# Four seams of a transformer block on eight cores: an earlier transposition twice, an earlier gate chain, other stores at the end

## What was changed

Tile 0's last K unit moves from place 15 to place 13 of the first twenty, on all engines, and the transposition of tile 5 is issued in step 13 instead of 15. The last tile's third y quarter is computed and added in the round of the tile before it, and its transposition is issued after the first K unit of the next round instead of the second. The y stores of the last two tiles are issued by SyncE at the end of its program, with semaphores of their own. At the start VectorE does tile 0's gates before it applies tile 1's first norm.

```diff
--- before.py
+++ after.py
@@ -109,7 +109,7 @@
     "sf_c", "sf_un", "sf_v0", "sf_v1", "sf_v2", "sf_v3",
     "sf_k0", "sf_k1", "sf_k2", "sf_v4", "sf_v5", "sf_v6", "sf_v7",
     "st_c", "st_un0", "st_un1", "st_un2", "st_un3", "st_un4",
-    "st_q0", "st_q1", "st_o0", "st_o1", "st_y0", "st_y1",
+    "st_q0", "st_q1", "st_o0", "st_o1", "st_y0", "st_y1", "st_z0", "st_z1",
 
     "x_mm", "x_ev", "t_xn", "t_un", "t_k0", "t_k1", "t_k2", "ld_qt0", "ld_qt1", "ld_qt2", "ld_qt3",
     "t_p0", "t_p1", "t_p2", "t_p3", "t_p4", "t_r0", "t_r1", "t_r2",
@@ -251,6 +251,7 @@
         self.ld_c = (S.ld_c0, S.ld_c1)
         self.st_un = (S.st_un0, S.st_un1, S.st_un2, S.st_un3, S.st_un4)
         self.st_y = (S.st_y0, S.st_y1)
+        self.st_z = (S.st_z0, S.st_z1)
         self.st_q = (S.st_q0, S.st_q1)
         self.ld_qs = (S.ld_qs0, S.ld_qs1)
         self.ld_os = (S.ld_os0, S.ld_os1)
@@ -354,14 +355,18 @@
     return 4 * (R.NT - 4) + 4 * qd + (t - (R.NT - 4))
 
 
+KFIRST = [(t, qd) for qd in range(4) for t in range(G)]
+KFIRST.insert(13, KFIRST.pop(15))
+
+
 def k_order(t, qd):
 
-    return qd * G + t if t < G else 4 * t + qd
+    return KFIRST.index((t, qd)) if t < G else 4 * t + qd
 
 
 def k_unit(R, t, qd):
     if t < G:
-        return 4 * G + qd * G + t
+        return 4 * G + k_order(t, qd)
     if t < R.NT - 4:
         return 8 * t + qd
     return 8 * (R.NT - 4) + 4 * (t - (R.NT - 4)) + qd
@@ -709,7 +714,7 @@
             pe_ya(e, K, G + 1, 3)
         if j == 10:
             pe_gate_a(e, K, G + 2)
-        pe_k(e, K, R, j % G, j // G)
+        pe_k(e, K, R, *KFIRST[j])
     for t in range(G, R.NT):
         f = t + 2
         if G + 2 < f < R.NT:
@@ -718,7 +723,6 @@
         if f < R.NT - 1:
             pe_c(e, K, f, 5)
         if f == R.NT:
-            pe_ya(e, K, f - 1, 2)
             pe_ya(e, K, f - 1, 3)
         for qd in range(1, 4):
             pe_k(e, K, R, t, qd)
@@ -728,6 +732,8 @@
                 pe_c(e, K, f, 5)
             if f == R.NT - 1 and qd > 1:
                 pe_ya(e, K, f, qd - 2)
+            if f == R.NT - 1 and qd == 3:
+                pe_ya(e, K, f, 2)
         if t < R.NT - 4:
             pe_v(e, K, R, t, 0)
         if f < R.NT - 1:
@@ -1248,8 +1254,8 @@
     dve_ln1_stats(e, K, 0)
     dve_ln1_apply(e, K, 0)
     dve_ln1_stats(e, K, 1)
+    dve_gates_a(e, K, own, 0)
     dve_ln1_apply(e, K, 1)
-    dve_gates_a(e, K, own, 0)
     for f in range(G):
         for s in range(4):
             dve_y(e, K, R, f, s)
@@ -1280,7 +1286,7 @@
             dve_ln2_aggr(e, K, R, G + 1)
         if j == 5:
             dve_ln2_apply(e, K, R, G + 1)
-        dve_rope_k(e, K, R, j % G, j // G)
+        dve_rope_k(e, K, R, *KFIRST[j])
         if j == 10:
             dve_gates_a(e, K, own, G + 2)
     for t in range(G, R.NT):
@@ -1293,7 +1299,6 @@
                 dve_ln1_apply(e, K, f + 1)
         dve_rope_k(e, K, R, t, 0)
         if f == R.NT:
-            dve_y(e, K, R, f - 1, 2)
             dve_y(e, K, R, f - 1, 3)
             dve_ln2(e, K, R, f - 1)
         for qd in range(1, 4):
@@ -1302,6 +1307,8 @@
                 dve_y(e, K, R, f, qd - 1)
             if f == R.NT - 1 and qd > 1:
                 dve_y(e, K, R, f, qd - 2)
+            if f == R.NT - 1 and qd == 3:
+                dve_y(e, K, R, f, 2)
         if f < R.NT - 1:
             dve_y(e, K, R, f, 3)
             dve_ln2(e, K, R, f)
@@ -1624,7 +1631,7 @@
         if j == 9:
             act_c(e, K, R, G + 1, K.bank(5, 256, 384))
     for j in range(4 * G):
-        act_k(e, K, R, j % G, j // G)
+        act_k(e, K, R, *KFIRST[j])
         if j == 1:
             act_rstd(e, K, ln1(G + 2) - 1)
         if j == 2:
@@ -2153,13 +2160,10 @@
                 load_wo(e, K, R, 9 + h)
             if h == 7 and 1 <= i < R.NQ:
                 pool_oT(e, K, R, i)
-            if h % 2 == 0 and 0 <= i - 4 < R.NQ and i != R.NQ + 2:
+            if h % 2 == 0 and 0 <= i - 4 < R.NQ - 2:
                 pool_st_y(e, K, R, i - 4, h // 2)
-            if h == 7 and i == R.NQ + 1:
-                for s in range(4):
-                    pool_st_y(e, K, R, R.NQ - 2, s)
     for s in range(2):
-        e.wait_ge(K.st_y[s], 32 * R.NQ)
+        e.wait_ge(K.st_y[s], 32 * (R.NQ - 2))
 
 
 
@@ -2244,9 +2248,9 @@
     sp_x(e, K, R, G)
     for j in range(4 * G + 2):
         if j < 4 * G:
-            sp_k(e, K, j % G, j // G)
+            sp_k(e, K, *KFIRST[j])
         if j >= 2:
-            sp_st_k(e, K, (j - 2) % G, (j - 2) // G)
+            sp_st_k(e, K, *KFIRST[j - 2])
         if j == 1:
             st_c(e, K, R, G + 1)
         if j == 2:
@@ -2257,7 +2261,7 @@
             for dst, src in ((K.mc_sb, K.mcd), (K.sel_sb, K.seld),
                              (K.mwt_sb, K.mwtd), (K.mct_sb, K.mctd)):
                 e.dma_start(out=dst[:], in_=src[:]).then_inc(S.ld_cst, 16)
-        if j == 15:
+        if j == 13:
             sp_un(e, K, R, G)
         if j == 9:
             sp_x(e, K, R, G + 1)
@@ -2268,7 +2272,7 @@
             sp_xn(e, K, f + 1)
         for qd in range(4):
             sp_k(e, K, t, qd)
-            if f == R.NT and qd == 1:
+            if f == R.NT and qd == 0:
                 sp_un(e, K, R, f - 1)
                 sp_wq(e, K, R, 0)
                 sp_wq(e, K, R, 1)
@@ -2393,6 +2397,12 @@
     else:
         e.wait_ge(S.o_mm, 4 * (i - 1))
     e.dma_start(out=K.cu[i % 2], in_=K.cTd[i]).then_inc(K.ld_c[i % 2], 16)
+
+
+def sp_st_y(e, K, R, i, s):
+    e.wait_ge(K.S.y_add, 4 * (R.NT + i) + s + 1)
+    e.dma_start(out=K.yd[i][:, s * 512:(s + 1) * 512],
+                in_=y_place(K, R, 4 * i + s)[0]).then_inc(K.st_z[s % 2], 16)
 
 
 def sp_phase_b2(e, K, R):
@@ -2418,6 +2428,11 @@
                 sp_u(e, K, R, i - 2, h // 2 + 2)
             if h in (4, 6) and o1:
                 sp_u(e, K, R, i - 1, h // 2 - 2)
+    for i in (R.NQ - 2, R.NQ - 1):
+        for s in range(4):
+            sp_st_y(e, K, R, i, s)
+    for s in range(2):
+        e.wait_ge(K.st_z[s], 16 * 4)
 
 
 def each_role(e, K, program):
```

## The computation

```python
x = x + 0.5 * ffn(layernorm(x), gate_w, lora_A, lora_B)
x = x + attn(layernorm(x), wq, wk, wv, wo)
x = x + 0.5 * ffn(layernorm(x), gate_w, lora_A, lora_B)

# ffn: softmax over 8 experts, the top 2 renormalised, rank 16 each
probs = softmax(xf @ gate_w.T); w, sel = top_k(probs, 2); w = w / sum(w)
h = einsum('td,erd->ter', xf, lora_A)
out = einsum('ter,te,eor->to', h, combine, lora_B) * 2.0
# attn: 16 heads of 128, rotary q and k, causal window of 1024, softmax
valid = (k_pos > q_pos - 1024) & (k_pos <= q_pos)
out = softmax(where(valid, q @ k.T * 128**-0.5, min)) @ v @ wo
```

## Baseline

| what | value |
|---|---|
| time, 3 runs | 1522.63 us median (1510.63 to 1611.0) |
| the profiled execution | 1516.78 us; span of its slowest core, 6: 1514.9 us |
| spans of the eight cores | 1496.8 to 1514.9 us |
| granted TensorE clock, mean by core | 0.971 to 0.978 |
| busy: TensorE, VectorE, ScalarE, GpSimd | 92%, 62%, 43%, 26% of the span |
| chain that ended last, by engine | TensorE 48%, DMA 23%, SyncE's queue 8%, VectorE 7%, issue 7% |
| TensorE waits for VectorE's norms (L601) | 26.3 us in 8 waits, longest 11.4 |
| K and V units (L643) wait for a transposition | 8.1 us in 2 waits, longest 4.6 |

### One profiled run, no edit

How to read it: one execution, slowest core, us unless ns; L and a number is a source line. 1 busy time by engine, 2 the same in 40 slices (tenths; PEclk the granted TensorE clock), 3 DMA queues, 4 the chain that set the end, 5 groups by cost and what they waited for, 6 DMA issues and landing times.

```text
span 1514.9 us, 38107 instructions; the slowest of 8 cores (1496.8 to 1514.9 us)
## 1 busy us (share of the span) xinstructions
PE 1387.3 (92%) x12294; PEld 873.7 (58%) x12412; DVE 943.1 (62%) x1871; ACT 655.0 (43%) x1428; POOL 392.6 (26%) x773
## 2 busy tenths in 40 slices
PE   3789989999999999999999999968999999999993
PEld 2444434444444434799999989954555555555551
DVE  5742545654556541366778888864567787787853
ACT  2332112121121214355565656575565655666641
POOL 6010001212312212111114454461111333434321
PEclk9899999999999999999999999998999999999996
DMA  9999558999999659568999999999999999999962
GB/s 188 191 190 188 131 144 165 186 163 152 187 158 206 162 153 330 190 141 162 162 195 189 181 173 190 174 246 216 170 201 208 220 188 212 202 206 206 200 157 80
DMA packets 453961, 278.79 MB, mean 184 GB/s; under 512 B 377552, under 2 KB 409552, under 8 KB 451456
## 3 DMA queue, kind: packets, MB, share of 16 engines
q1 hardware_dynamic: 397584, 160.81, 58.7%
q0 software_dynamic: 53296, 112.82, 33.4%
q10 hardware_dynamic: 2880, 2.62, 0.6%
HBM read 156.52 MB, written 65.60 MB: 147 GB/s over the span
## 4 chain that ended last, share of the span: by engine, by line
PE 48%; DMA 23%; SPq 8%; DVE 7%; issue 7%; ACT 4%; POOL 1%; DVEq 0%; ACTq 0%; another core or an unknown queue 0%; POOLq 0%
PE ps_all L643 16%; PE ps_all L756 12%; DMA work<-work 10%; PE ps_all L924 7%; SPq L2168 7%; DMA y<-work 5%; DMA xu<-x_ext 4%; PE ps_all L810 4%; PE ps_all L846 4%; DMA kT_s<-work 3%; DVE stat L1087 2%; ACT work L1682 1%; PE ps_all L955 1%; PE ps_all L576 1%; PE ps_all L972 1%
## 5 line engine op out<-in xcount | busy, mean ns | idle before, releaser
L643 PE MATMUL ps_all<-w,work 128*128 128x512 bf16 x2254 | 513.4, 383 | 12.1 <-DMA work<-work 8.1
L643 PEld LDWEIGHTS ps_all<-w,work 128*128 128x128 bf16 x2304 | 225.3, 99 | 280.0 <-issue 20.6
L1353 DVE TENSOR_REDUCE nm<-ps_all 128x1 f32<-128x1024 f32 (+7 forms) x288 | 292.2, 1016 | 92.5 <-PE ps_all L821 74.8
L924 PE MATMUL ps_all<-w,work 128*128 128x512 bf16 x1091 | 289.7, 380 | 9.4 <-DVE work L1200 6.0
L1682 ACT ACTIVATE work<-ps_all,nm 128x1024 bf16<-128x1024 f32 (+7 forms) x226 | 216.4, 958 | 171.5 <-DVE nm L1353 125.5
L756 PE MATMUL ps_all<-work,w 128*128 128x128 bf16 x4608 | 279.5, 219 | 1.3 <-ACT work L1564 1.3
L756 PEld LDWEIGHTS ps_all<-work,w 128*128 128x128 bf16 x4608 | 263.0, 98 | 9.5 <-issue 1.9
L1087 DVE BATCH_NORM_STATS2 stat<-xu 128x6 f32<-128x512 f32 x192 | 128.7, 690 | 64.0 <-DMA xu<-x_ext 50.4
L924 PEld LDWEIGHTS ps_all<-w,work 128*128 128x128 bf16 x1152 | 104.7, 98 | 102.1 <-issue 11.3
L810 PE MATMUL ps_all<-w,work 128*128 128x512 bf16 (+3 forms) x520 | 138.0, 343 | 14.1 <-ACT work L1682 7.2
L2015 POOL TENSOR_TENSOR work<-work,mwt_sb 128x128 bf16<-128x128 bf16 x160 | 70.5, 440 | 271.0 <-DMA work<-work 222.9
(11 more groups left out here) (111 smaller groups left out, 1485.1 us busy)
## 6 DMA issues: line engine op xcount, KB each, us to landing
tab<-x_ext SPq DMA_DIRECT2D x72, 256.0 KB, 4.8
y<-work POOLq DMA_DIRECT2D x72, 256.0 KB, 5.2
xu<-x_ext SPq DMA_DIRECT2D x15, 1024.0 KB, 7.3
xu<-wq SPq DMA_DIRECT2D x13, 1024.0 KB, 7.6
work<-unT_s SPq DMA_DIRECT2D x18, 512.0 KB, 5.3
w<-kT_s POOLq DMA_DIRECT2D x36, 256.0 KB, 5.2
w<-v_s POOLq DMA_DIRECT2D x36, 256.0 KB, 4.9
w<-wv POOLq DMA_DIRECT2D x16, 512.0 KB, 34.5
```

Source lines behind the costliest of these rows:

```text
L643: i = e.matmul(K.bank(kv_bank(r)), K.unT[t % G][:, c * 128:(c + 1) * 128], K.w(w, qd, c), start=(c == 0), stop=(c == NCH - 1))
L924: m = e.matmul(K.bank(5 + g % 2), K.oT[i % 2][:, c * 128:(c + 1) * 128], K.w(K.w1, qd, c), start=(c == 0), stop=False)
L1353: e.reduce_max(K.nm[:, n % 4:n % 4 + 1], reg[:, 0:128 * len(kv)], axis=AX, negate=True).then_inc(S.a_max, 1)
```

## Expected

The prediction took later work to be bound by TensorE, 92% busy and waiting only at seams. Its terms, 1.9 + 2.0 + 3.2 + 1.5 = 8.6 us, were taken as 8; it predicted 1513 us, range 1499 to 1524.

## On the chip

The kernel now needs 0.77% less time.

The changed kernel took 1507.05 us (median of 16 runs, 1496.17 to 1647.15) against 1518.98 us for the kernel before (16 runs). The ratio is 0.9923 with a 95% interval of 0.9901 to 0.9945: 11.7 us sooner (0.0077 x 1519), 8.4 to 15.0. The highest times are runs in which the cores of one die had a lower clock; the ratio leaves them out. The profiled execution took 1512.23 us.

A forecast was written before the change was run, and what follows sets the result against it.

The forecast's parts named there:

- The end: End of program: SyncE, idle there, issues each of the last two stores sooner than GpSimd and lands it sooner, 1.5 us.
- The seam before tile 5: TensorE's 4.60 us wait for tile 5's transposition: issued some 7 us sooner, but last K eviction also needed, so 2.0 us.
- the delay of K transpositions that the prediction feared: Before tile 5, SyncE's K transpositions behind the moved transposition are delayed by about 1 us.
- Later work is bound by TensorE, so the shifts should be kept: After the seams: shifts kept apart from some loss at later waits, so 8 us taken of the 8.6 us sum.
- The risk that the prediction named: Moved transpositions and wq loads hold up K work, earlier start meets weights not landed; gains become new waits, 1530 us.
- The start: Tile 0's gates ahead of the second norm: gates and first y addition about 1.9 us sooner, norm falling into VectorE's wait.
- The last seam: Before the last tile: transposition one unit earlier, 1.4 us of y work ahead, hides nearly all of 3.49 us: 3.2 us.
- The sum: All four places together: 1.9 + 2.0 + 3.2 + 1.5 = 8.6 us, 0.6% of 1522.63, taken as 8.

## Review

### Why the prediction was right, and where it was wrong

The prediction was 1513 us and 8 us of gain, from a sum of 1.9 + 2.0 + 3.2 + 1.5 us. Measured were 1507.05 us and 11.7 us (8.4 to 15.0). The direction and the range hold, but 8 us lies just below the interval, and that the sum came as near as it did is in part luck: the end was counted 3.8 us too small, while the 2.0 us counted for the seam before the sixth tile (tile 5) did not last.

**The main cause.** The largest part that reaches the end is the end of the program itself. Before, GpSimd waited for its last stores and then drained (its last instruction before the program ends), 4.70 us on the four cores with 18 tiles and 9.29 us on the four with 22, and the end stood behind it. With the last stores on SyncE, GpSimd had drained by 1492.7 us on core 6, 17 us before the end, beside the last tile's work. From the last y addition to the end it took 13.2 us before and 7.9 us after on 18-tile cores, 13.5 and 3.1 us on the others. With this part alone the kernel took 0.9967 of the time before (0.9929 to 1.0004), 5.9 us less by the slowest core; with one wait added to the changed kernel that makes GpSimd end last again, the same stretch went back to 11.9 and 12.0 us. The 18-tile cores end last, so it is their 5.3 us that count, and hardly the 10.4 us of the others. The second part is the seam before the last tile, 4.4 us.

**The end: right direction, the term mis-sized.** The prediction took 1.5 us for faster issue and landing of the last two stores, moved from GpSimd to SyncE. It measured 5.3 us on the 18-tile cores. From the start of the last y addition to the landing of all stores it took 5.55 us before and 5.00 us after (means of the four cores), of which 0.5 us is the earlier issue; landing was hardly faster (4.31 and 4.25 us from the last store's issue). So the named mechanism gave 0.55 us, and the stretch from there to the end, with the drain in it, 4.7 us (7.6 to 2.9). The hint was in the trace: on core 6 the last store was issued at 1502.98, and the span ends at 1514.9, 12 us later, where that store had landed after about 4 us. The prediction counted what came before the last store, not what came after it.

**The seam before tile 5: the step that failed.** A K unit is one tile times one quarter of the K weights, and its eviction is ScalarE's copy of the result. The prediction said that tile 5's first K unit also needs the last of the first twenty K evictions, and so counted 2.0 us (its own figures, with 1 us of delay, give 1.8). With the transposition sooner, TensorE had gone through that unit before that eviction even began (the small matmul behind the unit at 224.07, the eviction at 224.19 us). The eviction came 1.7 us later than before (222.48), so the delay of K transpositions that the prediction feared is there, but nothing waited for it. In the code the unit goes to one of five banks and needs only the eviction five units back. Measured with this part alone, the matmul behind the unit came 6.2 us sooner (225.9 for 232.1, mean of four cores): the whole wait of 4.6 to 5.2 us, and the slow stretch after it, in which the unit had taken 5.30 us instead of 3.62.

**"Later work is bound by TensorE, so the shifts should be kept": failed.** The prediction went by TensorE's busy share, 92% of the span. But between tile 7 and tile 17 the DMA engines were busy 0.93 of the time on core 0, and SyncE's queue had little room. Six microseconds sooner, TensorE ran into x tiles that had not landed: VectorE's waits for x on 18-tile cores rose from 11.6 to 29.3 us on average (from 1.0 to 30.7 on the core with the largest contrast), and the next ten tiles took 297 us instead of 289. Such waits were there before too, 26.6 us of them on the slowest core of the profile, where TensorE then waited 5.2 us for y additions between 360 and 460 us; so its waits did not all lie at seams. With this part alone the kernel took 1.0016 of the time before (0.9985 to 1.0046). With the 16 weight copies out of the way as well, the same ten tiles took 286.2 to 288.6 us and the gain stayed to the end of phase A (the part up to the attention), which shows that those copies are what it ran into. The loads of x themselves travelled as long with the copies as without (7.4 and 7.1 us); they were issued late, 4.4 us instead of 0.6 behind VectorE's last norm, as SyncE's queue was still busy with what stands ahead of them; the transpositions there landed after 7.2 us instead of 4.2. The risk that the prediction named, gains that turn into new waits, is thus what happened, at this one seam and by loads of x rather than by weights.

**The start: right, kept by about half as far as tile 6.** The predicted 1.9 us for doing tile 0's gates ahead of the second norm were 2.4 at the first y addition, and the norm did fall into VectorE's wait. Over the 18-tile cores of three kernels with the earlier gates and four without, the lead was 2.5 us at tile 4's gates (78.0 and 80.5 us) and 1.2 us at tile 6's (137.0 and 138.2, with a standard error of 0.4); it was 0.7 us in the changed kernel's own profile and 2.0 with this part alone. Tile 5's x did not come sooner by as much, and in the changed kernel all four 18-tile cores had a stretch of 3.4 us at half clock near 99 us, where one had it before, and two with this part alone. Alone, this part gave 0.9998 (0.9965 to 1.0031), so whether any of it reaches the end isn't shown.

**The last seam: right.** Predicted were 3.2 us for issuing the last tile's transposition one K unit earlier; 4.4 us measured on 18-tile cores (95.6 to 91.2 us): the wait of 3.5 us on all four, and 1.7 us more on the two where half clock had followed it. The two weight loads and the later K transpositions behind it held up nothing that TensorE needed. Alone: 0.9981 (0.9948 to 1.0014).

**The sum.** What stays on 18-tile cores is 5.3 us at the end and 4.4 us at the last seam, 9.7 us, within the interval of 8.4 to 15.0. That the 4.4 us come through the attention unchanged is argued and not shown, as single cores differ there by more. The four parts alone multiply to 0.9962 (0.9967 x 0.9981 x 1.0016 x 0.9998), each with an uncertainty of about 0.3%, so they neither confirm nor refute the 0.9923 of the whole. Why the parts together seem to give more than each alone stays open.

### What to carry to other kernels

Look at what stands between the last useful instruction and the end of the span: if it is longer than a store takes to land, list the raw instructions there, and let an engine whose drain is long issue its last DMA early. An idle gap of TensorE ahead of a stretch with full DMA engines is not all gain when closed: here the gap was also the time in which SyncE's queue caught up. So look at whether the next loads are issued as soon as their buffer is free or stand behind other transfers in their queue, not at TensorE's busy share. When a gap is closed, add the half-clock stretch behind it to the price, and read from the code which buffer or bank a unit really waits for.

### What the runs showed of the hardware

GpSimd's drain at the end of the program takes 4.70 us on cores that run one branch of the program and 9.29 us on those that run the other, the same on all four cores of a kind, and 4.05 and 8.64 us where GpSimd issues eight stores less. With those eight stores on SyncE it took 4.05 us whether it stood behind their landing or ran before the last four of them were issued. SyncE's drain took 0.01 to 0.05 us. What sets its length these runs don't tell. The Trainium skill, "VectorE: DVE Perf Modes", section "The DRAIN you can't avoid", says of the drains that the runtime puts around a program that they take about 12 ns each on all five engines. The drains here stand at the end of the kernel's own block. SyncE's, 10 to 50 ns, are near that figure; GpSimd's are not, and the measurement decides.

On 18-tile cores another 2.5 us lie between SyncE's last wait and its drain (1507.04 and 1509.55 us after), on 22-tile cores 0.06 us. The former leave the program by a jump over the other branch. Before, GpSimd spent 2.6 us at the same place.

TensorE's clock fell to 0.50 for 3.4 to 6.8 us during or right behind the idle gap near 225 us on all eight cores of the kernel before (2.9 to 5.2 us long), and on none of the changed kernel, where the gap was closed. With the K unit moved alone, one core of eight had 3.4 us of half clock at 231 us, around a wait of 2.17 us that ended at 230.30. The Trainium skill, "TensorE: Matmul & The Clock Gate", part "The HAM clock gate", says that the clock is at 1.2 GHz by default and released by activity; the rows agree with it: 0.50 is 1.2 GHz, and it stands where TensorE had been idle.
